# PSUM banks shared out anew: two for the score maxima and three for the dense steps

## The chip, the cores and the metric

The kernel runs on one core of one Trainium2 chip. The metric is the device time of one execution in microseconds (us); the kernel before was timed three times. The engines are TensorE (PE; its weight loads are PEld), VectorE (DVE), ScalarE (ACT), GpSimd (POOL) and SyncE (SP), which issues most DMAs. Each engine works through its own queue in order; they meet at semaphores only.

## The reference

One transformer block with modulated norms, for x of 8 batches x 1024 tokens x 256 features, in float32:

```
mod = (silu(c) @ wmod).reshape(8, 6, 1, 256); sa, ca, ga, sb, cb, gb = its six parts
ga, gb = sign times max(|.|, 0.25)
h = layernorm(x) * (1 + ca) + sa
x = x + ga * attention(h)     # 16 heads of 16, causal softmax; q, k, v, o: x@w.T + (x@a.T@b.T)/16
h = layernorm(x) * (1 + cb) + sb
x = x + gb * ffn(h)           # 4 experts, the best 2 of a softmax gate:
                              # sum_e w_e * relu(h@Wi.T + (h@A_e.T)@B_e.T) @ Wo.T
```

The softmax over 1024 keys is exact: for every query and head the maximum of its scores is found first, and then the scores are computed again with the maximum taken off inside the matmul.

## The kernel before

**Batches and plan.** `prologue_plan`, eight `body_plan`s and `epilogue_plan` are lists of steps, written out in Python. `walk` hands each list to every engine, so all engines meet the same steps in the same order; the function `run` of an engine says what it does for a step. A semaphore's target is the number of steps of a kind that the list held so far (`done`). A body works on the attention of one batch (`pre` and `lead`), the output projection, second norm, routing and feed-forward of the batch before (`post`), and the first norm of the next one (`ahead`). The first body has no `post`, the last no `pre`; the six between are called full batches here.

**Units.** A body has 4 groups of 4 heads with 12 units each; a unit is one block of 128 keys against up to 512 queries. Beside a unit's value product (`pv`, L911) TensorE is given the scores of the next unit (`qk`, L896), some maxima (`mx`, L880 and L884), and dense steps, spread by their cost.

**Maxima.** A `mx` step computes up to 512 scores a query, for one to four heads, into one bank of the PSUM tensor `mxs`; VectorE reduces them (L1311). A group has 39 such steps, a full batch 156. TensorE waits with `after(pe, max_free, done("mx") - MAX_BANKS + 1)` (L872): for the reduction of the step `MAX_BANKS` back. After the last, `ms` forms the negative maxima, and `nm` (L972) turns them.

**Dense steps.** All other products share the tensor `dense`. `DENSE` names the steps that take a bank; `with_banks` gives the banks out in turn, passing over one that a chain still holds. A chain is opened by one step and closed by a later one (`GOES_ON`): `pa`, `pj` (projection, L841); `va`, `vp` and `oa`, `op` (values, output, L849); `fa`, `fx`, `fb` (hidden layer, L855, L922, L928); `wa`, `w` (last product, L998, L936). `t1`, `t2`, `ct`, `ce`, `rb` are transposes (L861), `mt` one more (L967), `rt` and `rx` belong to the routing, `su` to the setup. A step that takes a bank waits until that bank's last user was emptied (`dense_free`, L944), by ScalarE (`t1`, `t2` L1082, `vp` L1094, `ct`, `mt` L1102, `rb`, `nm`) or VectorE (`pj` L1328, `ce`, `op`, `rx`, `fb` L1365, `w` L1374). The steps of `needs_all` (L346) wait until all banks were emptied. `fb` is finished only when ScalarE has applied the relu (L1076), and GpSimd adds its result to `hid` (L756).

**VectorE's own chains.** Beside reductions and evacuations VectorE does the norms (`ls`, `ln`) and the routing (`ro`), in pieces that stand in the plan between the maxima. Each piece is a row of small instructions, and TensorE's maxima wait behind them for their reductions.

PSUM has 8 banks: two for scores (`st`), one for `ov`, three for `mxs`, two for `dense`.

Of the kernel before, what the change touches and what calls it, by code (L numbers as in the profile page):

```python
# [32 lines left out]
P = 128  # L33
# [24 lines left out]
UNITS = attention_units()  # L58
NU = len(UNITS)
GROUPS = 4  # L60
MAX_BANKS = 3
SCORE_BANKS = 2
NM_UNIT = NU - 3
HALF_READ = (7, NU - 1)
# [3 lines left out]
def max_steps():  # L68

    steps = []  # L70
    for qt in range(8):
        if qt >= 4:
            steps += [(h, 1, qt, 0) for h in range(HG)]
        heads = {0: [4], 1: [2, 2] if qt < 4 else [2, 1, 1]}.get(qt % 4, [1] * HG)
        steps += [(sum(heads[:i]), n, qt, qt // 4) for i, n in enumerate(heads)]
    assert len(steps) % MAX_BANKS == 0
    return steps


# [248 lines left out]
def with_banks(plan, first):  # L328

    n, steps, open_at = first, [], {}  # L330
    for s in plan:
        bank = None
        if s[0] in DENSE:
            bank = n % 2 if n % 2 not in open_at.values() else 1 - n % 2
            assert bank not in open_at.values() and not (open_at and needs_all(s)), (s, open_at)
            n = bank + 1
        elif s in open_at:
            bank = open_at.pop(s)
        if s[0] in GOES_ON:
            open_at[GOES_ON[s[0]], *s[1:]] = bank  # L340
        steps.append((s, bank))
    assert not open_at
    return steps, n % 2


def needs_all(step):  # L346

    return step[0] in ("rt", "rx") or step[0:2] in (("su", 1), ("su", 5), ("ct", 0), ("oa", 0)) or step in (
        ("pa", "q", 0, 0), ("fa", 0, 0))


def walk(eng, batches, run, late=None, passes=(), until=None):

    counts = {}
    bank_next = [0]

    def phase(plan, it):
        steps, bank_next[0] = with_banks(plan, bank_next[0])
        held_back = []
        for s, bank in steps:
            def done(name, now=dict(counts)):
                return now.get(name, 0)
            if held_back and s[0] not in passes:
                run(*held_back.pop())
            if s[0] == late:
                held_back.append((s, done, it, bank))  # L370
            else:
                run(s, done, it, bank)
                if held_back and s[0] == until:
                    run(*held_back.pop())
            for n in tallied(s, bank):
                counts[n] = counts.get(n, 0) + 1
            if s[0] in ("mt", "rb"):
                counts["turned"] = counts["full"]
            if s[0] in ("vp", "rx"):
                counts[f"{s[0]} bank{bank}"] = counts[f"bank{bank}"]  # L380
        assert not held_back

    phase(prologue_plan(), -1)
    phase(body_plan(pre=True, post=False, lead=True, ahead=True), 0)
    for it in range(1, batches - 1):
        phase(body_plan(pre=True, post=True, lead=True, ahead=it + 2 < batches), it)
    phase(body_plan(pre=False, post=True, lead=False, ahead=False), batches - 1)
    phase(epilogue_plan(), batches)
# [8 lines left out]
def adaln_block(nc, x, wq, aq, bq, wk, ak, bk, wv, av, bv, wo, ao, bo, Wg, bg, Wi, Wo, A, Bm, c, wmod, out):  # L397
# [15 lines left out]
    with ExitStack() as ctx:  # L413
# [3 lines left out]
        def sem(name):  # L417
            return ctx.enter_context(nc.semaphore(name))
# [82 lines left out]
        st = ctx.enter_context(nc.psum_tensor("st", [P, SCORE_BANKS, HB], F32))  # L501
        ov = ctx.enter_context(nc.psum_tensor("ov", [P, HB], F32))
        mxs = ctx.enter_context(nc.psum_tensor("mxs", [P, MAX_BANKS, HB], F32))
        dense = ctx.enter_context(nc.psum_tensor("dense", [P, 2, HB], F32))

        def dense_bank(bank):

# [8 lines left out]

        def evacuated(eng, done):

            for i in range(2):
                after(eng, dense_free[i], done(f"bank{i}"))  # L520

        q_d, k_d = (nc.dram_tensor(f"{w}_parts_scratch", [2, P, 3, S], BF16, kind="Internal").ap() for w in "qk")
# [20 lines left out]
        norm2_ready = sem("norm2_ready")  # L543
        norm_chain = sem("norm_chain")
        dense_full = sem("dense_full")
        dense_free = [sem(f"dense_free{i}") for i in range(2)]
        base_full = sem("base_full")
        relu_done = sem("relu_done")
        part1_ready = sem("part1_ready")
# [42 lines left out]
        def _(sp):  # L592
# [20 lines left out]
            def run(step, done, it, bank):  # L613
# [15 lines left out]
                elif kind == "ps":  # L629
                    ot, later = a  # L630
                    sp.wait_ge(part3_ready, done("pj") - later)
                    for s in range(2):
                        for half in range(2):
                            after(sp, stack_in[s][half], done(f"rs{s}{half}") * ((2 * SPLIT + 1) * 16))
                    for dst, src in ((q_d, q_part), (k_d, k_part)):
                        sp.dma_start(dst[ot], src[:, ot, :, :]).then_inc(parts_out[ot], 16)
                elif kind == "rs":
                    slot, half, g = a
                    ot, lower = divmod(g, 2)
                    after(sp, scores_ready, done("qk"))  # L640
                    sp.wait_ge(parts_out[ot], done(f"ps{ot}") * (2 * 16))
                    rows = slice(lower * HG * DH, (lower + 1) * HG * DH)
                    cols = slice(half * HB, (half + 1) * HB)
                    sp.wait_ge(blank_out, 16)
                    sp.wait_ge(ones_ready, 2 * 16)
                    sp.dma_start(q_st[KS:KS + 2, slot, :, cols], blank_d.rearrange("r (j n) -> r j n", j=HG)
                                 ).then_inc(stack_in[slot][half], 16)
                    for s in range(SPLIT):
                        for dst, src, part in ((q_st, q_d, Q_PARTS[s]), (k_st, k_d, K_PARTS[s])):
                            heads = src[ot, rows, part, cols].rearrange("(j d) n -> d j n", j=HG)  # L650
                            sp.dma_start(dst[s * DH:(s + 1) * DH, slot, :, cols],  # L651
                                         heads).then_inc(stack_in[slot][half], 16)
                elif kind == "vs":
                    i = a[0]
                    for b in range(2):
                        after(sp, dense_free[b], done(f"vp bank{b}"))
                    rows = v_d[done("vs") // 4 % 2].rearrange("(t p) d -> p t d", p=P)
                    sp.dma_start(rows[:, 2 * i:2 * i + 2, :], v_rows[:, i % 2]).then_inc(v_out[i % 2], 16)
                elif kind == "vg":
                    g = a[0]  # L660
                    after(sp, pv_done, done("pv") - VG_UNIT - 1)
                    for i in range(2):
                        sp.wait_ge(v_out[i], 16 * done(f"vs{i}"))
                    sp.wait_ge(consts_ready, 7)
                    rows = v_d[done("vg") // GROUPS % 2].rearrange("(t p) d -> p t d", p=P)
                    for j in range(HG):
                        head = slice((HG * g + j) * DH, (HG * g + j + 1) * DH)
                        sp.dma_start(v_g[:, g % 2, :, j, 0:DH], rows[:, :, head]).then_inc(vg_in[g % 2], 16)
                elif kind == "nm":
                    sp.wait_ge(dense_free[bank], done(f"bank{bank}") + 1)  # L670
                    for j in range(HG):
                        sp.dma_start(q_st[KS:KS + 2, a[0], j, :], m_row[2 * j:2 * j + 2, :]).then_inc(m_row_in, 16)
                elif kind == "w":
                    half, t = a
                    sp.wait_ge(out_ready, done("w") + 2)
                    sp.dma_start(out_t[it - 1, 4 * half + t], ob[:, t % 2, :]).then_inc(out_done[t % 2], 16)
# [99 lines left out]
        def _(pe):  # L776
# [87 lines left out]
            def run(step, done, it, bank):  # L864
                kind, *a = step
                db, db_b = dense_bank(bank)
                if kind == "mx":
                    slot, h0, heads, qt, chunk = a
                    n = max_keys(qt, chunk)
                    k0 = chunk * HB  # L870
                    bank_m = max_steps().index(tuple(a[1:])) % MAX_BANKS
                    after(pe, max_free, done("mx") - MAX_BANKS + 1)  # L872
                    for part in range(1 + qt // 4):
                        pe.wait_ge(stack_in[slot][part], done(f"rs{slot}{part}") * ((2 * SPLIT + 1) * 16))
# [64 lines left out]
                elif kind in DENSE:  # L939
# [34 lines left out]
                    elif kind == "pa":  # L974
                        project(db, 0, *a)
                        return
                    elif kind in ("va", "oa"):
                        token_rows(db, 0, "vp" if kind == "va" else "op", *a)
                        return
                    elif kind == "rt":  # L980
# [131 lines left out]
        def _(dve):  # L1112
# [23 lines left out]
                setup_link(nc.vector.tensor_copy(eb_w[:, :, 5, :], eb_w[:, :, 0, :]))  # L1136

            def setup_gates():
                dve.wait_ge(dense_free[0], 2)
                dve.wait_ge(dense_free[1], 1)  # L1140
                setup_link(nc.vector.tensor_scalar_add(mod_t[:, :, 2:4], mod_t[:, :, 2:4], 1.0))
                setup_link(nc.vector.tensor_scalar_add(mod_t[:, :, 6:8], mod_t[:, :, 6:8], 1.0))
                setup_link(nc.vector.tensor_scalar(gate_sgn[0:NB, :], gate_raw[0:NB, :], 0.0, 2.0,
# [119 lines left out]
            def run(step, done, it, bank):  # L1263
# [32 lines left out]
                    norm_stats(x1, a[0])  # L1296
                elif kind == "ro":
                    if a[0] == 0:
                        for i in range(2):
                            after(dve, dense_free[i], done(f"rx bank{i}"))  # L1300
                        after(dve, dense_full, done("turned"))
                    route(done("routed"), a[0])
                elif kind == "mx":
# [2 lines left out]
                    if tuple(a[1:]) == max_steps()[0]:  # L1306
                        after(dve, negm_split, done("ms"))
                    dve.wait_ge(max_full, done("mx") + 1)
                    src = mxs[:, max_steps().index(tuple(a[1:])) % MAX_BANKS, 0:heads * n].rearrange("p (j k) -> p j k", k=n)
                    dst = negm[:, qt] if chunk == qt // 4 else negm_left[:, qt - 4]  # L1310
                    nc.vector.tensor_reduce(dst[:, h0:h0 + heads], src, axis=AX.X, op=ALU.max,  # L1311
                                            negate=True).then_inc(max_free, 1)
# [90 lines left out]
```

## Time and profile before

| | |
|---|---|
| Median of 3 runs | 1972.65 us (1972.18 to 1976.28) |
| The profiled execution | 1980.25 us, its span 1978.5 |
| TensorE matmuls busy | 1802.2 us, 91% of the span |
| VectorE, ScalarE, GpSimd busy | 62%, 48%, 27% |
| Granted TensorE clock, mean | 0.973 |
| Prologue; first body; a full batch; last body; epilogue | to 95 us; to 279; 229.1 each, to 1652; to 1862; to 1978.5 |

Busy TensorE time is the time that its matmuls are listed, and these are listed longer than the next one has to wait. In a timeline the brackets hold the idle time of the engine before an instruction, and what ended it; idle times of 0.15 us and less are not listed. A releaser is given by line: `DVE second L1365` is the evacuation of `fb`. Times in rows are us from the start of the span.

### The profile page before, as it was taken

The numbers are of one execution on the slowest core, as the hardware profiler recorded it, in microseconds if no ns is written. First come the engines' busy times: TensorE is split into PE (matmuls) and PEld (weight loads), VectorE is DVE, ScalarE is ACT, GpSimd is POOL, SyncE is SP. The second block draws the span as 40 slices with busy tenths as digits, with TensorE's granted clock in tenths as the row PEclk, the third lists the DMA queues.
The fourth block names the chain that finished last, engine by engine and source line by source line (L and its number), as shares of the span: only waits on it lengthen the run. The fifth ranks groups of instructions, "written<-read, shape, count | busy, mean of one in ns | idle before, by whom it ended". The sixth has DMA issues, their size and how long they took to land.

```text
span 1978.5 us, 31549 instructions
## 1 busy us (share of the span) xinstructions
PE 1802.2 (91%) x10868; PEld 942.1 (48%) x10868; DVE 1234.0 (62%) x2681; ACT 941.8 (48%) x1701; POOL 532.9 (27%) x833
## 2 busy tenths in 40 slices
PE   7698889999989999999989999899999999899868
PEld 5343344454544555454644545444554545344535
DVE  3676577657676567756686577766677555753131
ACT  2255465544555455544455445544455444544320
POOL 2112122322313222233223222133222232133223
PEclk9789899999999999999999999999999999899979
DMA  7613432313321313223323223213222222220000
GB/s 179 146 54 91 82 82 55 76 42 75 74 80 39 94 44 81 68 41 76 85 60 71 52 67 85 67 41 92 60 47 66 45 76 57 39 42 23 25 0 22
DMA packets 249862, 128.69 MB, mean 65 GB/s; under 512 B 158214, under 2 KB 244834, under 8 KB 249708
## 3 DMA queue, kind: packets, MB, share of 16 engines
q1 hardware_dynamic: 245564, 125.61, 26.4%
q10 hardware_dynamic: 4144, 1.07, 0.4%
q8 instruction: 92, 1.51, 0.3%
q14 instruction: 62, 0.51, 0.1%
HBM read 83.06 MB, written 41.97 MB: 63 GB/s over the span
## 4 chain that ended last, share of the span: by engine, by line
PE 71%; DVE 17%; ACT 5%; issue 3%; SPq 2%; DMA 2%; POOL 0%; POOLq 0%; DVEq 0%; ACTq 0%
PE dense L855 11%; PE ov L911 11%; PE st L896 10%; PE mxs L880 8%; PE dense L998 6%; PE dense L936 5%; PE dense L841 5%; PE dense L849 4%; DVE negm L1311 4%; DVE negm_left L1311 3%; PE dense L861 3%; PE mxs L884 2%; PE dense L928 2%; ACT probs L1046 2%; SPq L651 2%
## 5 line engine op out<-in xcount | busy, mean ns | idle before, releaser
L1046 ACT ACTIVATE probs<-st 128x512 f32<-128x512 f32 (+1 forms) x1216 | 672.6, 576 | 717.6 <-PE st L896 715.1
L1311 DVE TENSOR_REDUCE negm<-mxs 128x1 f32<-128x384 f32 (+4 forms) x736 | 444.9, 617 | 258.0 <-PE mxs L884 255.3
L896 PE MATMUL st<-q_st,k_st 98*128 98x512 bf16 (+3 forms) x1536 | 451.8, 332 | 24.8 <-ACT probs L1046 17.4
L880 PE MATMUL mxs<-k_st,q_st 96*128 96x512 bf16 (+3 forms) x1280 | 401.3, 324 | 34.9 <-DVE negm_left L1311 20.8
L1311 DVE TENSOR_REDUCE negm_left<-mxs 128x1 f32<-128x512 f32 x512 | 343.1, 687 | 141.7 <-PE mxs L880 140.6
L911 PE MATMUL ov<-probs,v_g 128*32 128x512 f32 (+3 forms) x3072 | 332.0, 505 | 1.4 <-POOL probs L743 1.4
L855 PE MATMUL dense<-c_t,wi_t 128*128 128x512 f32 x512 | 266.3, 606 | 12.3 <-DVE second L1365 11.6
L880 PEld LDWEIGHTS mxs<-k_st,q_st 96*128 96x128 bf16 x1280 | 123.4, 98 | 269.9 <-issue 103.4
L756 POOL TENSOR_TENSOR hid<-hid,second 128x512 f32<-128x512 f32 x128 | 161.8, 1266 | 305.3 <-DVE second L1365 305.3
L896 PEld LDWEIGHTS st<-q_st,k_st 98*128 98x128 bf16 x1536 | 142.4, 99 | 169.6 <-ACT probs L1046 71.0
L740 POOL TENSOR_TENSOR fence<-fence 128x1 f32<-128x1 f32 x256 | 51.5, 201 | 621.8 <-ACT probs L1046 621.8
L884 PE MATMUL mxs<-k_st,q_st 128*128 128x128 bf16 x1024 | 187.9, 224 | 11.1 <-DMA k_st<-k_parts_scratch 10.3
L1365 DVE SCALAR_TENSOR_TENSOR second<-dense,ratio_b 128x512 f32<-128x512 f32 x128 | 88.3, 690 | 136.9 <-PE dense L928 136.9
L743 POOL TENSOR_SCALAR_AFFINE_SELECT probs<-probs 128x512 f32<-128x512 f32 x256 | 163.3, 638 | 0.0
L841 PE MATMUL dense<-h_t,w_t 128*128 128x512 f32 x256 | 132.7, 608 | 9.3 <-DVE second L1365 7.4
L884 PEld LDWEIGHTS mxs<-k_st,q_st 128*128 128x128 bf16 x1024 | 94.4, 100 | 86.6 <-issue 32.7
L998 PE MATMUL dense<-wo_t,hid 128*128 128x256 f32 x512 | 122.0, 381 | 7.5 <-DVE second L1365 7.5
L911 PEld LDWEIGHTS ov<-probs,v_g 128*32 128x32 f32 x3072 | 60.9, 108 | 132.4 <-issue 99.7
L1076 ACT ACTIVATE hid<-dense 128x512 f32<-128x512 f32 x128 | 76.5, 598 | 96.0 <-PE dense L922 94.3
L936 PE MATMUL dense<-wo_t,hid 128*128 128x256 f32 x512 | 121.0, 379 | 0.0
L769 POOL TENSOR_TENSOR ob<-ob,x 128x256 f32<-128x256 f32 x64 | 47.2, 738 | 243.8 <-DVE ob L1374 243.8
L855 PEld LDWEIGHTS dense<-c_t,wi_t 128*128 128x128 f32 x512 | 87.4, 190 | 48.4 <-DVE second L1365 19.9
(165 smaller groups left out, 1700.8 us busy)
## 6 DMA issues: line engine op xcount, KB each, us to landing
q_st<-q_parts_scratch SPq DMA_DIRECT2D x384, 64.0 KB
k_st<-k_parts_scratch SPq DMA_DIRECT2D x384, 64.0 KB
q_parts_scratch<-q_part SPq DMA_DIRECT2D x16, 768.0 KB, 3.3
k_parts_scratch<-k_part SPq DMA_DIRECT2D x16, 768.0 KB, 5.2
xin<-in_L_attn_x SPq DMA_DIRECT2D x8, 1024.0 KB, 5.8
values_scratch<-v_rows SPq DMA_DIRECT2D x32, 256.0 KB, 2.1
v_g<-values_scratch SPq DMA_DIRECT2D x128, 64.0 KB, 3.9
x<-in_L_attn_x SPq DMA_DIRECT2D x16, 512.0 KB, 4.3
```

The costliest lines, as they stand in the source:

```text
L743: nc.gpsimd.affine_select(out=tri, in_=tri, compare_op=ALU.is_ge, fill=0.0, base=0, pattern=[[0, HG], [1, P]], channel_multiplier=-1).then ...
L756: nc.gpsimd.tensor_tensor(hid[:, ft, :], hid[:, ft, :], second[:, ft % 2, :], ALU.add).then_inc(hid_ready, 1)
L841: return nc.tensor.matmul(db[:, :], w_t[:, WNAMES.index(which), k, ot * P:(ot + 1) * P], h_t[:, k, half * HB:(half + 1) * HB], start=(k == ...
L855: nc.tensor.matmul(db[:, :], wi_t[:, k, ft * P:(ft + 1) * P], c_t[:, k, half * HB:(half + 1) * HB], start=(k == 0), stop=False)
L880: last = nc.tensor.matmul(mxs[:, bank_m, j * n:j * n + left], q_st[0:KS, slot, h0 + j, qt * P:(qt + 1) * P], k_st[0:KS, slot, h0 + j, k0:k ...
L884: last = nc.tensor.matmul(mxs[:, bank_m, j * n + left:(j + 1) * n], q_st[:, slot, h0 + j, qt * P:(qt + 1) * P], k_st[:, slot, h0 + j, qt * ...
L896: last = nc.tensor.matmul(st[:, score_bank(ch, kt, h0), j * n:(j + 1) * n], k_st[0:KS + 2, slot, h0 + j, kt * P:(kt + 1) * P], q_st[0:KS + ...
L911: last = nc.tensor.matmul(ov[32 * j:32 * j + 32, HB - n:HB], v_g[:, slot, kt, j, :], probs[:, par, j, 0:n], start=(kt == 0), stop=(kt == 4 ...
L936: last = nc.tensor.matmul(db[:, 0:D], hid[:, ft, t * P:(t + 1) * P], wo_t[:, ft, :], start=False, stop=(ft == FT - 1))
L998: nc.tensor.matmul(db[:, 0:D], hid[:, ft, t * P:(t + 1) * P], wo_t[:, ft, :], start=(ft == 0), stop=False)
L1046: nc.scalar.activation(probs[:, par, h0:h0 + heads, 0:n], st[:, score_bank(ch, kt, h0), 0:heads * n].rearrange("p (j q) -> p j q", q=n), A ...
L1311: nc.vector.tensor_reduce(dst[:, h0:h0 + heads], src, axis=AX.X, op=ALU.max, negate=True).then_inc(max_free, 1)
```

## The change

`mxs` gets two banks, `dense` three. `with_banks` gives out three banks in turn. The bank of a maximum follows from the count of maxima in place of its place in the group, since 39 is no multiple of 2. Before, `va` waited for `t1` by way of its bank; now it waits for the evacuation of the last `t1` on every bank. Waits on "all banks" have three parts in place of two. The order of the steps stays the same on every engine, and so does each instruction that computes.

```diff
-MAX_BANKS = 3
+MAX_BANKS = 2
+DENSE_BANKS = 3
...
@@ with_banks
-            bank = n % 2 if n % 2 not in open_at.values() else 1 - n % 2
-            assert bank not in open_at.values() and not (open_at and needs_all(s)), (s, open_at)
+            bank = next(i % DENSE_BANKS for i in range(n, n + DENSE_BANKS) if i % DENSE_BANKS not in open_at.values())
+            assert not (open_at and needs_all(s)), (s, open_at)
...
-    return steps, n % 2
+    return steps, n % DENSE_BANKS
@@ walk
-            if s[0] in ("vp", "rx"):
+            if s[0] in ("vp", "rx", "t1"):
                 counts[f"{s[0]} bank{bank}"] = counts[f"bank{bank}"]
@@ adaln_block
-        dense = ctx.enter_context(nc.psum_tensor("dense", [P, 2, HB], F32))
+        dense = ctx.enter_context(nc.psum_tensor("dense", [P, DENSE_BANKS, HB], F32))
...
@@ evacuated; SyncE, step vs; VectorE, step ro
-            for i in range(2):
+            for i in range(DENSE_BANKS):
...
@@ TensorE, step mx
-                    bank_m = max_steps().index(tuple(a[1:])) % MAX_BANKS
+                    bank_m = done("mx") % MAX_BANKS
@@ TensorE, steps va and oa
+                        if kind == "va":
+                            for i in range(DENSE_BANKS):
+                                after(pe, dense_free[i], done(f"t1 bank{i}"))
                         token_rows(db, 0, "vp" if kind == "va" else "op", *a)
...
@@ VectorE, setup_gates
-                dve.wait_ge(dense_free[0], 2)
-                dve.wait_ge(dense_free[1], 1)
+                for i in range(DENSE_BANKS):
+                    dve.wait_ge(dense_free[i], 1)
```

## Rows read from the trace of the kernel before

**Rows 1.** The page: busy time by engine; the chain that ended last.
```profile
PE 1802.2 (91%) x10868; PEld 942.1 (48%) x10868; DVE 1234.0 (62%) x2681; ACT 941.8 (48%) x1701; POOL 532.9 (27%) x833
...
PE 71%; DVE 17%; ACT 5%; issue 3%; SPq 2%; DMA 2%; POOL 0%; POOLq 0%; DVEq 0%; ACTq 0%
```
**Rows 2.** Waits of TensorE, 279.3 to 1652 us: total, times, longest.
```profile
PE mxs L880 <- DVE negm_left L1311: 11.8, 17, 1.2
...
PE dense L855 <- DVE second L1365: 9.1, 18, 0.6
PE dense L841 <- DVE second L1365: 7.4, 12, 0.7
PE dense L998 <- DVE second L1365: 6.2, 6, 1.2
...
PE dense L861 <- ACT low_st L1102: 1.9, 6, 0.3
PE dense L861 <- ACT c_t L1082: 1.6, 6, 0.3
```
**Rows 3.** Timeline of TensorE, 801 to 816 us: start, length, instruction, [idle before].
```profile
804.63 0.39 PE L880 MATMUL mxs<-k_st,q_st 96*128 96x512 bf16 x1 [0.34 <-DVE negm_left L1311]
...
806.83 0.39 PE L880 MATMUL mxs<-k_st,q_st 96*128 96x512 bf16 x1 [1.25 <-DVE negm_left L1311]
...
808.36 0.38 PE L880 MATMUL mxs<-k_st,q_st 96*128 96x512 bf16 x1
...
808.79 1.02 PE L841 MATMUL dense<-h_t,w_t 128*128 128x512 f32 x2
810.28 0.39 PE L880 MATMUL mxs<-k_st,q_st 96*128 96x512 bf16 x1 [0.46 <-DVE negm_left L1311]
```
**Rows 4.** Timeline of TensorE and VectorE around the second `fa`.
```profile
822.08 0.38 PE L896 MATMUL st<-q_st,k_st 98*128 98x512 bf16 x1
822.11 0.69 DVE L1365 SCALAR_TENSOR_TENSOR second<-dense,ratio_b 128x512 f32<-128x512 f32 x1 [0.98 <-PE dense L928]
...
822.85 1.13 PE L855 MATMUL dense<-c_t,wi_t 128*128 128x512 f32 x2 [0.40 <-DVE second L1365]
```
**Rows 5.** Waits of TensorE, the whole span.
```profile
PE dense L855 <- DVE second L1365: 11.6, 22, 0.8
...
PE dense L998 <- DVE second L1365: 7.5, 8, 1.2
```
**Rows 6.** Timeline of VectorE, 795 to 816 us.
```profile
806.09 0.68 DVE L1311 TENSOR_REDUCE negm_left<-mxs 128x1 f32<-128x512 f32 x1
...
809.53 2.48 DVE L1311 TENSOR_REDUCE negm_left<-mxs 128x1 f32<-128x512 f32 x4
```
**Rows 7.** Timeline of VectorE and TensorE around 859 us.
```profile
859.24 1.29 DVE L1311 TENSOR_REDUCE negm_left<-mxs 128x1 f32<-128x512 f32 x2 [1.15 <-PE mxs L880]
...
859.48 0.39 PE L884 MATMUL mxs<-k_st,q_st 128*128 128x128 bf16 x4
...
859.99 0.39 PE L880 MATMUL mxs<-k_st,q_st 96*128 96x512 bf16 x1
```
**Rows 8.** Timeline of TensorE in the first batch.
```profile
106.71 0.61 PE L880 MATMUL mxs<-k_st,q_st 96*128 96x512 bf16 x1 [1.99 <-DVE negm L1311]
```
**Rows 9.** Prologue: busy times, clock and DMA of a stretch; timeline of TensorE.
```profile
62.60:72.10 9.50, 9.06 (x44) 5.48 (x44) 8.07 (x15) 1.76 (x3) 1.15 (x1) 0.50 0.44 120
...
71.21 1.29 PE L880 MATMUL mxs<-k_st,q_st 96*128 96x512 bf16 x3
```
**Rows 10.** Timeline of TensorE and ScalarE, 28 to 36 us.
```profile
32.79 3.45 PE L849 MATMUL dense<-w_t,h_t 128*128 128x256 f32 x11
33.04 0.78 ACT L1082 ACTIVATE h_t<-dense,mod 128x512 f32<-128x512 f32 x1 [0.54 <-PE dense L861]
```
**Rows 11.** Busy time of PE, PEld, DVE, ACT, POOL (instructions), clock, DMA.
```profile
577.40:580.70 3.30, 3.30 (x7) 1.15 (x6) 3.17 (x8) 1.74 (x3) 0.00 (x0) 0.50 0.54 50
806.60:809.90 3.30, 2.98 (x9) 1.17 (x9) 3.16 (x9) 1.73 (x4) 0.00 (x0) 1.00 0.85 80
```

More of the change, by code:

```diff
@@ L75, in max_steps @@
         steps += [(sum(heads[:i]), n, qt, qt // 4) for i, n in enumerate(heads)]
-    assert len(steps) % MAX_BANKS == 0
     return steps
@@ L545, in adaln_block @@
         dense_full = sem("dense_full")
-        dense_free = [sem(f"dense_free{i}") for i in range(2)]
+        dense_free = [sem(f"dense_free{i}") for i in range(DENSE_BANKS)]
         base_full = sem("base_full")
@@ L654, in run @@
                     i = a[0]
-                    for b in range(2):
+                    for b in range(DENSE_BANKS):
                         after(sp, dense_free[b], done(f"vp bank{b}"))
@@ L1298, in run @@
                     if a[0] == 0:
-                        for i in range(2):
+                        for i in range(DENSE_BANKS):
                             after(dve, dense_free[i], done(f"rx bank{i}"))
@@ L1308, in run @@
                     dve.wait_ge(max_full, done("mx") + 1)
-                    src = mxs[:, max_steps().index(tuple(a[1:])) % MAX_BANKS, 0:heads * n].rearrange("p (j k) -> p j k", k=n)
+                    src = mxs[:, done("mx") % MAX_BANKS, 0:heads * n].rearrange("p (j k) -> p j k", k=n)
                     dst = negm[:, qt] if chunk == qt // 4 else negm_left[:, qt - 4]
```

## Prediction

> **What bounds the kernel now.** I read the page first, then the waits of TensorE, then the timelines of TensorE and VectorE where those waits lie. On the page TensorE's matmuls cover 91% of the span and hold 71% of the chain that ended last, VectorE 17% of it [rows 1]. So TensorE, which works through one written order of steps, sets the time. It loses time only where the step at the head of its queue waits, and everything behind that step (scores, dense steps, maxima) is late with it. The change alters two of these waits: a dense step waits until its bank was emptied, a maximum until VectorE has reduced an earlier maximum. The reader is to see both in the waits of the six full batches, 279 to 1652 us [rows 2]: 9.1 us before `hidden` (L855), 7.4 before `project` (L841) and 6.2 before L998, each ended by the evacuation of L1365; 1.6 and 1.9 before transposes (L861), ended by ScalarE; 11.8 before maxima.
>
> The view counts too little: a 512-column matmul is listed 0.38 us long, but two of them leave within 0.43, from 808.36 to 808.79 [rows 3]. In one case a score matmul starts at 822.08, so `fa` could follow at 822.30; it starts at 822.85, 0.05 after its bank was emptied, 0.55 late with 0.40 listed [rows 4]. I add 0.16 to each listed wait.
>
> **The dense steps: what goes.** The `fa` of 822.85 gets the bank that L1365 is still emptying. With three banks it waits for the step three back, done some 6 us before. The same holds for the others of rows 2. What is late now and would not be:
> - `fa`: 9.1 + 18 x 0.16 = 12.0
> - `pa`: 7.4 + 12 x 0.16 = 9.3
> - `wa`: 6.2 + 6 x 0.16 = 7.2
> - fourth `t2`: 1.6 + 6 x 0.16 = 2.6
>
> Together 31 us in six batches. Waits too short for the view (third `ct`, under 0.2 in each batch) add 1. The whole span holds four more `fa` and two more `wa` than the six batches, 2.5 + 1.3 + 6 x 0.16 = 4.8 [rows 2, 5]: the last batch. In the epilogue `fa`, `t2` and `rb` wait under 0.5 each; I take 1.2. Sum of the dense side: -38. Ends: 0, if other waits take the place, and -41, if the `rb` waits (1.9 + 6 x 0.16) go as well, which I leave in for a reason given below. What is next late? VectorE starts the first maximum after each of these waits as soon as it is computed, so its work moves up with TensorE; scores wait for ScalarE in few places. `wa` 1,0 is followed by `w` 1,0, whose seventh weight block needs GpSimd's last addition; it gets there 0.3 us after that, so nothing is given back.
>
> **The maxima: what is added.** A maximum waits for the reduction two steps back instead of three. Where VectorE keeps up, that has ended long before. It bites where VectorE has a backlog.
>
> *Routing* (801 to 817 us in one full batch, and so in each). TensorE's maxima start at 804.63, 806.83, 808.36 and 810.28, three of them after a wait [rows 3]. The reduction two steps before the first of these ends at 806.77; four more follow from 809.53, 0.60 apart, the first ending at 810.22 [rows 6]. With two banks, VectorE's times unchanged:
> - 804.63 waits for 806.77: 806.84, 2.2 later
> - 806.83 comes 0.88 behind it, after the value product: 807.72, 0.9 later, its old wait being used up
> - 808.36 waits for 810.22: 810.28, 1.9 later
> - the `pj` of 808.79 then runs 0.86, so 810.28 becomes 811.57, 1.3 later
>
> TensorE leaves with 1.3. The two `mt` behind it feed copies on ScalarE that run without pause up to `rb`, so banks freed for `mt` 1 and `rb` 1 gain nothing; a slack of 0.15 before `fa` 0,0 remains: +1.15. A wait costs the largest of a run, not the sum, since VectorE does not slow down: that is the choice on which the forecast rests. Ends for this stretch: 0 and 5.3 (the last rival).
>
> *Two shorter runs.* At 859.48 the reduction two back is the first of the pair at 859.24 and ends at 859.93; the next maximum waits for the second, 860.53, in place of 859.99 [rows 7]: +0.6. Near 933 us, where the next batch is normalised, the same working gives +0.53. A wait near 777, under 0.12, is covered by the wait of `nm` behind it.
>
> Per full batch 1.15 + 0.6 + 0.53 = 2.3; six batches, the last of them without the 933 case: +13.2. The last batch has the first two, 0.6 each: +1.2.
>
> *First batch.* VectorE is behind from 100 to 115 us; TensorE's longest wait there is listed with 1.99 [rows 8]. By the same working it leaves with +1.0; three later runs leave 0.4, 1.2 and 0.6, and what is left over 0.3 goes into waits for DMA and `nm`: +3.5, with 0 and 12 as ends (12 if nothing is covered).
>
> *Prologue.* 39 maxima, bound by VectorE. At full clock a maximum is ready 0.05 + 0.39 + 0.04 = 0.48 us after the reduction two back, VectorE needs 0.60 for one [rows 6], so nothing is lost. From 62.6 to 72.1 the granted clock is 0.50, the 1.2 GHz level; a maximum takes 0.43 to issue and some 0.63 until it is ready [rows 9], 0.73 in all, and a setup step of 0.85 stands between some: +1.8, ends 0 and 4.
>
> **The added waits.** `va` now waits for all four `t1`. Behind it on TensorE stand `vp` and all projections. It matters in the prologue alone: L849 starts at 32.79, the last `t1` is emptied at 33.82 [rows 10]. That `t1` itself starts some 0.5 us sooner, so +0.5; a setup step gains 0.2: +0.3. In later batches these `t1` are long done. The third wait before steps that need all banks, on SyncE before `vs` and on VectorE before `ro`, is met when the other two are: 0, at most 0.05 each.
>
> **The clock.** Long waits let the clock fall. In the batch shown the routing stretch holds 1.00; in one of the six it is at 0.50 for 3.3 us [rows 11]. That costs 1.65 at most; part of it is spent waiting, and I take 1.0. The waits there grow to 2.0 and 1.0 us, so I take two more falls: +2; ends 0 and 10.
>
> Sum: -38 + 13.2 + 1.2 + 3.5 + 1.8 + 0.3 + 2 = -16. The profiled execution took 1980.25 (span 1978.5 and 1.75 around it): 1964.3. The median is 1972.65, 7.6 lower; the same -16 gives **1957**.
>
> **The rivals.** *The maxima lose nothing* (10%). If VectorE's backlog moves up by what TensorE gains, only the prologue's and first batch's waits stay: -38 + 5 = -33, 1940. For it: two banks still let a reduction run beside the next maximum. Against: in the routing stretch the reductions follow each other without a pause [rows 6]. The Trainium skill, "Perfetto Trace Analysis", section "Matmuls", asks that independent groups rotate through different banks, so that an evacuation overlaps the next group's matmuls; two banks do, and by that rule this is the outcome. The trace does not bear it out: a reduction ends 2.2 us after the step that would need its bank [rows 3, 6].
>
> *The clock falls in every batch* (16%). The remaining falls, and longer ones: +8, so -8, 1965. For it: one batch of six does already, and in the first batch a matmul is listed with 0.61 in place of 0.38 after the wait of 1.99 [rows 8]. Against: in the batch shown a wait of 1.25 passes at full clock [rows 3, 11]. The Trainium skill, "TensorE: Matmul & The Clock Gate", section "A second HAM failure mode: psum-queue depth-cycling", says that short idle times between matmul groups that cycle through banks can make the clock swing between its levels; that speaks against this change, and the one batch that fell agrees.
>
> *The gain is given back* (13%). A `fa` that starts sooner meets a busy ScalarE, or waits for VectorE at `nm` and `t2`. If half of the 31 is lost: -0.5, 1972. Against: VectorE is idle when those waits end.
>
> *Slower* (11%). A waiting maximum also holds up the dense steps and scores that feed VectorE; VectorE runs dry and does not catch up, so every late step is paid, not the largest of a run. Place: the 13 maxima from 800.8 to 814 us. Price: 13 x 0.60 = 7.8, less the 2.5 waited now (0.34 + 1.25 + 0.46 + 3 x 0.16 [rows 3]): 5.3 in place of 1.15, +4.1 a batch, +25 in six, and some 10 more in the prologue and first batch: -16 + 35 = +19, 1992. It decides once the extra passes 2.7 us a batch (16 over six). For it: by my own working VectorE idles 0.6 us before the reduction of 810.28. Against: it has caught up at 815.
>
> **How the numbers follow.** Forecast 50%, its own range 1948 to 1966. The range of eight in ten takes in the first rival nearly whole, and the second and third: 1939 to 1975. Less than 0.2%, 4 us, cannot be told from no change. Faster: the forecast, the first rival, nearly all of the second, a little of the third: 0.78. Same: the rest of these, 0.11. Slower: the last, 0.11.
>
> **What would show it.** The waits of L855, L841 and L998 on L1365 should be gone; the wait of L880 on VectorE should grow from 11.8 us to between 20 and 28 in the six batches; the maximum after the four-head step in routing should wait about 1.8 us; a full batch should last 226.5 us in place of 229.1. I am wrong if `fa` waits for ScalarE instead, if VectorE idles before reductions throughout the routing stretch, or if the clock drops there in each batch.

## The result and the profile after

The kernel after takes 1966.56 us (median of 16 runs, 1961.99 to 1972.62) against 1976.71 for the kernel before beside it (16 runs, 1972.18 to 1981.42): ratio 0.9948, 95% interval 0.9939 to 0.9957. That is 10.2 us between the medians, or 0.5%, faster. The forecast was 1957, 16 us faster; the measurement lies inside its range of 1939 to 1975, and 0.6 us above the narrower range of 1948 to 1966 that the forecast gave for itself.

The page after, busy time by engine. TensorE has the same 10868 matmuls and 0.6 us less listed work than before [rows 1]; what changed is when they could start.

```profile
span 1963.3 us, 31621 instructions
...
PE 1801.6 (92%) x10868; PEld 943.5 (48%) x10868; DVE 1239.0 (63%) x2681; ACT 939.6 (48%) x1701; POOL 530.5 (27%) x833
```

To see where the time went, one step that occurs once per batch is enough: the routing product `rt` (L983, after it L986). The summary of one line in the timeline gives the shortest, median and longest matmul in ns and then the first and last start; it stands here for before and for after:

```profile
L983 PE MATMUL dense<-c_t,rout_t x128: 379/379/637, 329.4 to 1891.6; 128*32 128x256 f32 x128
```

```profile
L986 PE MATMUL dense<-c_t,rout_t x128: 376/379/634, 341.2 to 1878.1; 128*32 128x256 f32 x128
```

The timeline has the sixth `rt`, that of the sixth full batch, in before and in after:

```profile
1475.90 1.07 PE L983 MATMUL dense<-c_t,rout_t 128*32 128x256 f32 x16 [0.51 <-DVE rest L1328]
```

```profile
1473.42 1.07 PE L986 MATMUL dense<-c_t,rout_t 128*32 128x256 f32 x16 [0.56 <-issue]
```

| Stretch | before | after | change |
|---|---|---|---|
| start to the first `rt` | 329.4 | 341.2 | +11.8 |
| five periods of a full batch, to the sixth `rt` | 1146.5 | 1132.2 | -14.3 |
| to the last `rt` (last batch, start of the epilogue) | 415.7 | 404.7 | -11.0 |
| to the end of the span | 86.9 | 85.2 | -1.7 |

A full batch went from 229.3 to 226.4 us; the forecast was 226.5. The prologue and first batch lost twice what was forecast: the first scores start at 93.19 in before and 100.89 in after, 7.7 us later, and the first full batch is 12.1 later (a maximum at the border starts at 279.22 and 291.32), so the first batch adds 4.4. The third row gained more than forecast, on which more below. The two profiled spans differ by 15.2, the medians by 10.2: the profiled execution of before (1980.25) is 3.5 above its median, that of after (1965.01) 1.5 below.

Waits of TensorE in the six full batches of the kernel after (total, times, longest):

```profile
PE mxs L880 <- DVE negm_left L1314: 15.0, 19, 1.8
...
PE mxs L884 <- DVE negm_left L1314: 4.1, 12, 0.6
...
PE dense L855 <- ACT ratio_b L1107: 1.7, 4, 0.5
```

The waits of L855, L841 and the last product on the second evacuation (9.1, 7.4 and 6.2 us in [rows 2]) have no row any more. In their place the maxima wait more: 15.0 at L880 and 4.1 at L884 in place of 11.8. The prediction expected the wait at L880 to grow to between 20 and 28; even with L884 it is 19.1, a little under that. The 1.7 before `fa` 0,0 is the `rb` wait, moved there: it was left in the sum for that reason.

The routing stretch of the batch shown in [rows 3]. First a maximum ahead of it, in before and then in after; then the four maxima of [rows 3], which are 810.75, 811.65, 814.20 and 816.25 here:

```profile
800.83 0.38 PE L880 MATMUL mxs<-k_st,q_st 96*128 96x512 bf16 x1
```

```profile
804.81 0.38 PE L880 MATMUL mxs<-k_st,q_st 96*128 96x512 bf16 x1
...
810.75 0.39 PE L880 MATMUL mxs<-k_st,q_st 96*128 96x512 bf16 x1 [1.68 <-DVE negm_left L1314]
...
811.65 0.39 PE L880 MATMUL mxs<-k_st,q_st 96*128 96x512 bf16 x1
...
814.20 0.61 PE L880 MATMUL mxs<-k_st,q_st 96*128 96x512 bf16 x1
...
816.25 0.38 PE L880 MATMUL mxs<-k_st,q_st 96*128 96x512 bf16 x1
```

Ahead of the stretch the two timelines are 3.98 apart; the four maxima are 6.12, 4.82, 5.84 and 5.97 later than in before, so they lost 2.1, 0.8, 1.9 and 2.0 there. The prediction had 2.2, 0.9, 1.9 and 1.3. The fourth is larger because the clock fell just then, as in the routing of three more full batches (from 1037.6, 1262.9 and 1491.6 us); in before, one of six had it [rows 11]. The row gives busy times and instructions of PE, PEld, DVE, ACT and POOL, then the granted clock, DMA share and GB/s:

```profile
812.40:815.70 3.30, 3.28 (x6) 0.95 (x5) 2.96 (x6) 1.58 (x3) 0.00 (x0) 0.50 0.45 38
```

Now the prologue, in the same view; the row of before continues [rows 9]:

```profile
72.10:82.00 9.90, 7.76 (x50) 3.93 (x48) 9.90 (x19) 2.35 (x4) 0.00 (x0) 1.00 0.56 120
```

```profile
62.60:74.50 11.90, 9.33 (x43) 5.40 (x43) 9.04 (x16) 1.75 (x3) 1.15 (x1) 0.50 0.47 124
74.50:93.60 19.10, 16.80 (x67) 8.33 (x67) 15.16 (x25) 3.56 (x6) 0.00 (x0) 0.50 0.64 138
```

In TensorE's timeline the maxima begin with L884 and are followed by `nm` (L972), again in before and in after:

```profile
62.63 0.61 PE L884 MATMUL mxs<-k_st,q_st 128*128 128x128 bf16 x4 [5.51 <-DMA k_st<-k_parts_scratch]
...
87.86 0.61 PE L972 MATMUL dense<-ident_b,m_w 128*8 128x128 bf16 x8 [2.15 <-DVE m_w L1320]
```

```profile
62.66 0.61 PE L884 MATMUL mxs<-k_st,q_st 128*128 128x128 bf16 x4 [6.70 <-DMA k_st<-k_parts_scratch]
...
95.17 1.01 PE L972 MATMUL dense<-ident_b,m_w 128*8 128x128 bf16 x8 [1.54 <-DVE m_w L1323]
```

Both kernels begin the maxima at the same time and at 0.50 of the clock (1.2 GHz); in after the clock had been there for longer (0.50 over 58.0 to 62.6, where before has 0.93). With three banks the clock is at 1.00 (2.4 GHz) from 72.1 on and VectorE is busy without a pause (9.90 of 9.90). With two banks TensorE stands still more in the first part (9.33 busy of 11.90, before 9.06 of 9.50), the clock stays at 0.50 through all 39 maxima, and VectorE is busy for only 15.16 of 19.10: it waits for TensorE. The stretch takes 32.5 us in place of 25.2. How much of that belongs to the part that the prediction had at 0.50 is read from VectorE's timeline, at the reduction of the four-head maximum behind it, in before and in after:

```profile
73.69 0.68 DVE L1311 TENSOR_REDUCE negm<-mxs 128x4 f32<-128x512 f32 x1
```

```profile
75.78 0.68 DVE L1314 TENSOR_REDUCE negm<-mxs 128x4 f32<-128x512 f32 x1
```

Up to there two banks cost 2.1 us; the other 5.2 of the 7.3 come behind it, where before has 1.00 and after 0.50.

### The profile page after: what moved, and what is told of

The parts are those of the page before. It is cut to its first block and busy times, and to the rows that moved or that the text cites. A ratio compares the mean times of both kernels' runs of the same rounds, so it can differ in the third digit from the quotient of the medians.

```text
span 1963.3 us, 31621 instructions
## 1 busy us (share of the span) xinstructions
PE 1801.6 (92%) x10868; PEld 943.5 (48%) x10868; DVE 1239.0 (63%) x2681; ACT 939.6 (48%) x1701; POOL 530.5 (27%) x833
## 5 line engine op out<-in xcount | busy, mean ns | idle before, releaser
L880 PE MATMUL mxs<-k_st,q_st 96*128 96x512 bf16 (+3 forms) x1280 | 408.1, 329 | 47.0 <-DVE negm_left L1314 26.7
L880 PEld LDWEIGHTS mxs<-k_st,q_st 96*128 96x128 bf16 x1280 | 124.0, 98 | 300.8 <-DVE negm_left L1314 98.6
L855 PE MATMUL dense<-c_t,wi_t 128*128 128x512 f32 x512 | 263.9, 601 | 3.3 <-ACT ratio_b L1107 2.4
L884 PE MATMUL mxs<-k_st,q_st 128*128 128x128 bf16 x1024 | 188.8, 225 | 14.9 <-DMA k_st<-k_parts_scratch 9.1
L884 PEld LDWEIGHTS mxs<-k_st,q_st 128*128 128x128 bf16 x1024 | 93.6, 100 | 90.6 <-issue 25.3
L841 PE MATMUL dense<-h_t,w_t 128*128 128x512 f32 x256 | 134.1, 613 | 1.1 <-ACT v_rows L1097 0.8
L855 PEld LDWEIGHTS dense<-c_t,wi_t 128*128 128x128 f32 x512 | 89.3, 191 | 33.3 <-issue 20.1
```

Source lines behind the costliest of these rows:

```text
L841: return nc.tensor.matmul(db[:, :], w_t[:, WNAMES.index(which), k, ot * P:(ot + 1) * P], h_t[:, k, half * HB:(half + 1) * HB], start=(k == ...
L855: nc.tensor.matmul(db[:, :], wi_t[:, k, ft * P:(ft + 1) * P], c_t[:, k, half * HB:(half + 1) * HB], start=(k == 0), stop=False)
L880: last = nc.tensor.matmul(mxs[:, bank_m, j * n:j * n + left], q_st[0:KS, slot, h0 + j, qt * P:(qt + 1) * P], k_st[0:KS, slot, h0 + j, k0:k ...
L884: last = nc.tensor.matmul(mxs[:, bank_m, j * n + left:(j + 1) * n], q_st[:, slot, h0 + j, qt * P:(qt + 1) * P], k_st[:, slot, h0 + j, qt * ...
```

## Experiments

Theory: in the batches the change does what the prediction worked out, and most of the surplus loss is the prologue's, where two banks leave the clock at 0.50. The rivals stand with each run. The code of the edits is abridged; `...` marks what is left out.

**The maxima's side alone.** The kernel before with two banks for the maxima; the third stays unused.

```
-MAX_BANKS = 3
+MAX_BANKS = 2
...
-bank_m = max_steps().index(tuple(a[1:])) % MAX_BANKS
+bank_m = done("mx") % MAX_BANKS
...
```

> Two banks for the maxima and still two for the dense steps, the eighth bank unused: the maxima's side of the change alone. Theory: it costs what the profile after shows where no dense step waited before: 7.7 us in the prologue, 4.4 in the first batch, some 2.3 in each of six full batches (13.7), 1.2 in the last, so 20 to 30 us above the kernel before, about 2002; the dense bank alone is then worth about 35. Rival A (VectorE never runs dry between maxima, so two banks are enough outside the prologue): 8 to 12 us above, about 1987, and the dense bank is worth only about 20. Rival B (every late maximum is paid in full): 45 us or more above, about 2025.

Measured: ratio 1.0148 (1.0131 to 1.0165), which is 29 us slower than before (31 by the medians: 2007.11 against 1976.13). Its first and sixth `rt` in the timeline, and its waits in the six full batches (L879, L854, L840 and L997 are L880, L855, L841 and L998 of before):

```profile
342.82 1.07 PE L982 MATMUL dense<-c_t,rout_t 128*32 128x256 f32 x16 [0.51 <-DVE rest L1327]
...
1501.09 1.07 PE L982 MATMUL dense<-c_t,rout_t 128*32 128x256 f32 x16 [0.51 <-DVE rest L1327]
```

```profile
PE mxs L879 <- DVE negm_left L1310: 14.9, 19, 1.7
...
PE dense L854 <- DVE second L1364: 9.1, 18, 0.6
...
PE dense L840 <- DVE second L1364: 5.4, 12, 0.6
...
PE dense L997 <- DVE second L1364: 3.5, 6, 0.6
```

A full batch takes (1501.09 - 342.82) / 5 = 231.65 us, 2.34 more than before; the prediction had 2.3 from three runs of maxima. The 2.34 is not these maxima alone: in the routing of four of the six batches the clock fell (from 360.5, 824.7, 1056.8 and 1288.9 us; in before of one), which the prediction priced apart, and the other way the three dense waits are shorter here than in [rows 2], 18.0 us in place of 22.7, so the maxima's delay takes the place of some of them. Rival A falls, since a full batch does lose, and B, since not every late step is paid. The waits of the dense steps are back, if a little shorter. What the third dense bank is worth is the difference from the kernel after: 1.0148 - 0.9948 is 39.5 us, and 231.65 - 226.45 = 5.2 in a full batch. The prediction had 38, and 32 / 6 = 5.3.

**The third bank lent to the maxima in the prologue.** The sharing becomes a state of the plan: a marker step says from where on the third dense bank counts to the maxima. A step that takes that bank over waits for its last user of the other kind.

```
+plan = [("shared", False)] if not post else []   # first batch on: two and three
...
 def with_banks(plan, first):
...
+    if s[0] == "shared": shared_by_maxima = s[1]; continue
+    if s[0] == "mx": bank = m % (MAX_BANKS + (shared_by_maxima and SHARED not in open_at.values())); m = bank + 1
-    bank = next(i % DENSE_BANKS for i in range(n, n + DENSE_BANKS) ...)
+    banks = DENSE_BANKS - shared_by_maxima
+    bank = next(i % banks for i in range(n, n + banks) ...)
...
```

> The kernel after, but the third dense bank is lent to the maxima for the prologue alone (three and two there, two and three from the first batch on). Theory: the prologue's extra 7.7 us come from two banks there: its length goes back to about 89, the granted clock is back at 1.00 by about 72, and the whole takes 7 to 8 us less than the kernel after, about 1959. Rival (51 us at half clock in the profiled run were luck of one execution, and the median of the kernel after holds little of it): within 2 us of the kernel after, about 1966.

Measured: 1962.66 us, ratio 0.993 (0.9917 to 0.9943).

Busy times and clock of a stretch, and TensorE's timeline at both ends of the maxima:

```profile
72.00:85.30 13.30, 10.23 (x66) 5.11 (x66) 13.30 (x25) 3.57 (x6) 0.00 (x0) 1.00 0.79 116
```

```profile
62.42 0.61 PE L903 MATMUL mxs<-k_st,q_st 128*128 128x128 bf16 x4 [5.03 <-DMA k_st<-k_parts_scratch]
...
87.53 0.61 PE L993 MATMUL dense<-ident_b,m_w 128*8 128x128 bf16 x8 [2.15 <-DVE m_w L1344]
```

The prologue is back: 25.1 us from first maximum to `nm`, the clock at 1.00 from 72 on, VectorE busy without a pause. In time the gain over the kernel after is 0.0018, 3.6 us, half of what was expected. In its profile the first `rt` starts at 333.7 (in after 341.2), so 7.5 are there up to that point, and at the sixth it is 9.8 ahead:

```profile
1463.59 1.07 PE L1007 MATMUL dense<-c_t,rout_t 128*32 128x256 f32 x16 [0.51 <-DVE rest L1352]
```

At the last `rt` (1874.3, in after 1878.1) only 3.8 are left, and its span is 3.8 shorter: in the two profiles the rest is lost between the sixth and the last `rt`. The clock falls of that stretch, shown below, are of that size; that the timed runs lose it there too is not shown.

**Extra work while TensorE waits for the first stacks.** Is the clock low because TensorE stood still before the first maximum?

```
...
 after(pe, max_free, done("mx") - MAX_BANKS + 1)
+if done("mx") == 0:
+    for i in range(14):
+        nc.tensor.matmul(st[:, 0, :], w_t[:, 0, 0, 0:P], h_t[:, 0, 0:HB], start=True, stop=True)
...
```

> The kernel after with 14 extra matmuls of 128x512 f32 into a bank of st that nobody reads yet, put in the prologue while TensorE waits 6.7 us for the first stacks (from 55.9 on; 14 x 0.44 = 6.2 us at full clock). They add work and no result. Theory (the low clock costs the prologue its 7.7 us, and it falls because TensorE stands still before the first maximum): the clock stays at 1.00 into the maxima, the maxima take what three banks took or less, and the kernel gets 5 to 8 us faster than the kernel after, about 1960. Rival C (the round trip over two banks is the cost, whatever the clock): no gain, 0 to 1 us slower. Rival D (the clock falls again a little later, between the maxima): 1 to 3 us faster.

Measured: 1972.08 us, ratio 0.9976 (0.9963 to 0.9989), some 5.5 us slower than the kernel after. One such matmul has two listed parts and takes twice what was assumed, so the 14 ran to 67.4 and held up the first maximum by 4.8 us (busy times and clock by stretch):

```profile
55.90:67.40 11.50, 11.50 (x28) 5.02 (x27) 1.85 (x6) 0.34 (x1) 0.60 (x1) 1.00 0.45 126
67.40:79.00 11.60, 8.83 (x45) 4.42 (x43) 9.49 (x16) 1.76 (x3) 1.16 (x1) 0.66 0.48 116
79.00:97.60 18.60, 16.33 (x67) 8.23 (x66) 14.68 (x25) 3.57 (x6) 0.00 (x0) 0.50 0.56 117
```

TensorE was busy and at 1.00 up to the first maximum, and the clock fell all the same once the maxima ran over two banks, and stayed at 0.50. So neither the idle time before them nor the lower clock of the kernel after there (0.50 over 58.0 to 62.6) is what holds it down, and the part of the theory that said so falls. Rival D told what the clock would do; its gain of 1 to 3 us was 0.8 (31.7 us from the first maximum, 67.47, to `nm`, 99.19), and the delay more than uses it up.

**Extra work between the maxima.** One matmul behind each of the prologue's 39 maxima, into a bank that nobody reads yet:

```
...
 last.then_inc(max_full, 1)
+if it < 0:
+    nc.tensor.matmul(st[:, 0, 0:256], k_st[0:KS, slot, h0, 0:P], q_st[0:KS, slot, h0, 0:256],
+                     start=True, stop=True)
...
```

> The kernel after with one extra matmul of 96x256 bf16 into a bank of st that nobody reads yet behind each of the prologue's 39 maxima: TensorE works where it waited for VectorE. Adds work and no result: 39 x 0.21 = 8 us at half clock, 4 us at full. Theory (the clock stays at half because TensorE does too little between maxima over two banks): the clock is back at 1.00 by about 75, and the prologue gets 2 to 6 us shorter than that of the kernel after. Rival (the clock does not answer to it): it stays at 0.50 through the maxima, and the prologue gets 3 to 8 us longer.

Measured: 1966.86 us, ratio 0.9955 (0.994 to 0.997): as the kernel after. The profiled execution, 1974.24 us, is the longest of the six, 7.4 above their median; the rows below are from it. The timeline at both ends of the maxima, and busy times and clock:

```profile
63.92 0.61 PE L884 MATMUL mxs<-k_st,q_st 128*128 128x128 bf16 x4 [8.09 <-DMA k_st<-k_parts_scratch]
...
92.09 0.61 PE L975 MATMUL dense<-ident_b,m_w 128*8 128x128 bf16 x8 [1.44 <-DVE m_w L1326]
```

```profile
75.60:90.70 15.10, 13.11 (x92) 6.79 (x92) 14.66 (x26) 3.57 (x6) 0.00 (x0) 1.00 0.83 175
93.90:124.60 30.70, 23.57 (x102) 8.86 (x103) 19.71 (x58) 11.04 (x20) 3.11 (x8) 0.50 0.10 10
```

Two banks as in the kernel after and 39 matmuls more, and the stretch takes 28.2 us in place of 32.5: the clock is at 1.00 and VectorE busy for 14.66 of 15.10. So of the 7.3 us that two banks cost there, 4.3 come back with the clock; the other 3 stay with the two banks and the extra matmuls, which this run does not tell apart. In this execution the gain is lost again before the first `rt`: that starts at 342.5, later than in the kernel after (341.2) by just the 1.3 us by which the maxima began later. On the way the clock is at 0.50 from 93.9 to 124.6; the kernel after is low there for the most part too (0.50 over 93.9 to 109.2, 0.72 over 109.2 to 124.6), so that stretch alone need not be all of it. Why the clock falls there, and where the other five executions lose the gain, was not settled.

**The kernel after again**, beside the next two:

> The kernel after itself, unchanged, beside the next two: whether its prologue at half clock (51.2 us at 0.50 in the first profile) is its rule or one execution's luck. Theory (two banks leave the clock at half): the clock is at 0.50 from about 60 to the last of the prologue's maxima again and the prologue takes 95 to 97 us; about 1966. Rival (luck): the clock is back by about 75 and the prologue takes 90 to 92.

Measured, on another chip than the four runs above: 1971.05 us against 1978.86 for the kernel before, ratio 0.9956 (0.9944 to 0.9968). The prologue's clock and busy times repeat themselves (and in the run with two and two banks it was at 0.50 over 61.7 to 92.7); the rival falls.

```profile
62.60:74.50 11.90, 9.37 (x44) 5.45 (x44) 9.13 (x16) 1.76 (x3) 1.15 (x1) 0.50 0.44 119
74.50:93.60 19.10, 16.76 (x67) 8.27 (x67) 15.09 (x26) 3.56 (x6) 0.00 (x0) 0.50 0.76 141
```

**The bank lent in the first batch too**, to the maxima:

```
...
-plan = [("shared", False)] if not post else []
+plan = [("shared", False)] if post else []
...
```

> The third dense bank is lent to the maxima in the prologue and in the first batch (three and two there), from the first full batch on two and three. Theory: the first batch's extra 4.4 us come from its maxima over two banks, since it has no dense work but projections: its length goes back to about 184, and the whole takes 3 to 5 us less than with the loan in the prologue alone, about 1958. Rival (the first batch lost by clock falls that come later or sooner whatever the banks): no change from the loan in the prologue alone, about 1962.

Measured: 1956.1 us, ratio 0.9886 (0.9873 to 0.9899), some 14 us under the kernel after measured beside it (0.9956), and by the ratios 8.7 under the loan in the prologue alone (0.993, on the other chip), where 3 to 5 were expected. The first `rt` starts at 325.6, 8.1 sooner than with the loan in the prologue alone, though the kernel before and the last kernel below, which share alike up to there, have 329.4 and 329.5. So the first batch's loss is that of its maxima over two banks, and it is 4 to 8 us. The lower end is the likelier: this execution is without a stretch at 0.50 that the other two have (191.6 to 201.8 us in before). The last kernel below, then this one:

```profile
193.10:203.30 10.20, 10.03 (x46) 4.08 (x44) 4.79 (x8) 5.42 (x10) 1.55 (x4) 0.50 0.58 103
```

```profile
193.10:203.30 10.20, 7.51 (x60) 3.29 (x60) 6.66 (x12) 4.26 (x9) 3.10 (x8) 1.00 0.56 81
```

The sixth and the last `rt` of this kernel, and those of the kernel after:

```profile
1456.64 1.07 PE L1007 MATMUL dense<-c_t,rout_t 128*32 128x256 f32 x16 [0.56 <-issue]
...
1865.87 1.93 PE L1007 MATMUL dense<-c_t,rout_t 128*32 128x256 f32 x16 [0.96 <-ACT c_t L1106]
```

```profile
1876.79 1.93 PE L986 MATMUL dense<-c_t,rout_t 128*32 128x256 f32 x16 [0.96 <-ACT c_t L1085]
```

They bear on another point. Behind the sixth `rt` this kernel shares its banks as the kernel after does, and yet needs 409.2 us to the last one where that needed 403.4 (1876.79 - 1473.42, from row to row). In its epilogue the clock was at 0.50 for a while (first row, this kernel); at the same distance from the end it was at 1.00 in the kernel after (second row), and at 0.50 in the kernel with extra work between the prologue's maxima, whose banks are shared just as in the kernel after (third row):

```profile
1835.50:1845.70 10.20, 8.37 (x29) 6.91 (x30) 0.68 (x2) 2.45 (x5) 0.00 (x0) 0.50 0.17 55
```

```profile
1846.50:1856.70 10.20, 6.58 (x57) 4.47 (x55) 1.15 (x3) 3.23 (x6) 1.50 (x3) 1.00 0.26 79
```

```profile
1855.20:1865.40 10.20, 8.43 (x29) 6.94 (x30) 0.68 (x2) 2.39 (x5) 0.00 (x0) 0.50 0.17 56
```

Of this difference 3.8 us lie between the last value product (1834.54 here, 1849.25 in after) and the last `rt`, where this fall is; it comes and goes with the sharing unchanged. The rest arises early in the last batch, at a wait for the key stacks `k_st` (1.79 us here, 0.68 in after) with another fall behind it; whether the sharing decides that one was not settled. So 4 to 6 us of this stretch move with the clock, and the 11.0 of the table above need not all be the change's.

**The bank lent in the routing stretch as well**: in each later batch it goes to the maxima for units 13 to 15.

```
+SHARED_UNITS = (13, 16)
...
+if post and u in SHARED_UNITS:
+    plan.append(("shared", u == SHARED_UNITS[0]))
...
```

> As the kernel with the loan in the prologue and the first batch, and in every later batch the third dense bank goes to the maxima for units 13 to 15, the routing stretch, in which the dense steps are two projections, one value step and one context step. Theory: the waits of 0.2 to 1.8 us there fall away, with them the clock falls behind them (four of six batches), and a full batch takes 1 to 2 us less: 224 to 225 for 226.2; the whole 6 to 11 us less than the kernel without this loan, about 1950. Rival (the routing chain holds VectorE, and PE meets the same delay behind it whatever the banks): no change, within 2 us.

Measured: 1949.1 us (1948.72 to 1949.87), ratio 0.985 (0.9837 to 0.9863), the fastest of all: 30 us under the kernel before and some 21 under the kernel after (0.9956, measured beside it); by the ratios it is 7 under the kernel without this loan, where 6 to 11 were expected. A full batch takes (1455.90 - 329.5) / 5 = 225.3 us, where that kernel has (1456.64 - 325.6) / 5 = 226.2.

```profile
795.17 0.39 PE L902 MATMUL mxs<-k_st,q_st 96*128 96x512 bf16 x1 [0.34 <-DVE negm_left L1338]
...
797.37 0.39 PE L902 MATMUL dense<-k_st,q_st 96*128 96x512 bf16 x1 [1.24 <-DVE negm_left L1338]
...
798.89 0.38 PE L902 MATMUL mxs<-k_st,q_st 96*128 96x512 bf16 x1
...
800.81 0.39 PE L902 MATMUL mxs<-k_st,q_st 96*128 96x512 bf16 x1 [0.46 <-DVE negm_left L1338]
...
1455.90 1.07 PE L1010 MATMUL dense<-c_t,rout_t 128*32 128x256 f32 x16 [0.56 <-issue]
```

The four maxima stand to each other as in [rows 3], wait for wait, one of them in the bank lent (`dense`). The rival falls: VectorE's backlog is the same, and a third bank takes TensorE past it. The gain is 0.9 in a full batch, a little under what was expected: where the bank is handed back, in unit 16, two maxima wait again (0.23 and 0.40 us, at 802.01 and 804.26). The clock falls in routing are fewer, as expected, but not all gone: one batch of six (from 1022.5 us), where the kernel without this loan has three (from 343.9, 1023.1 and 1248.4) and the kernel after four.

## Why the prediction held, point by point

- *The dense steps, -38.* Held. All the waits named are gone, and only the `rb` waits, which the sum had left standing, stand before `fa` 0,0 on ScalarE (1.7 us). The size is 39.5 by the two ratios, taken beside two banks for the maxima, where the waits to be saved were 18.0 us listed and not 22.7; the prediction had worked it out with three.
- *The maxima in full batches, 13.2.* Held: single maxima within 0.1 where the clock did not fall. The 2.34 us a batch against 2.3 is in part luck, since it holds four clock falls and takes the place of some dense waits; the sum of both terms and the clock, 226.4 against 226.5 for a batch, is the firmer test. The choice that a wait costs the largest of a run, not the sum, decided this: VectorE did catch up, and the rival "slower" with 25 us in these batches is refuted by the period of 226.4.
- *The prologue, +1.8.* This is the step that failed. It was worked out for 62.6 to 72.1 at the clock of 0.50, where 2.1 us measured bear it out, and took for granted that the clock rises at 72 as it did with three banks ("At full clock a maximum is ready ... so nothing is lost"). It did not rise; the loss is 7.3 us from first maximum to `nm`, and the bound of 4 for this term was too low for the same reason.
- *The first batch, +3.5.* Somewhat more, inside its ends of 0 and 12: 4.4 by the first scores and the first full batch, 4 to 8 by lending the bank.
- *The added wait of `va`, +0.3.* The wait is there, 1.4 us before the first `va`, but nothing is left of it: the first maximum starts at 62.66 in place of 62.63, when its stacks arrive.
- *The clock in routing, +2.* Three falls of six were counted on, four came, and the period of a full batch agrees within 0.1.
- *The last batch and the epilogue, -4.8 + 1.2 - 1.2.* The profiled gain is larger, but 4 to 6 us of that stretch move with the clock, so these rows can't size it.
- *The base.* 1957 was 16 under a median of three runs, 1972.65; over 16 runs the same kernel has 1976.71. Of the 9.6 us between 1957 and 1966.56, 4.1 are that; the other 5.5 are about what the prologue and first batch lost beyond the forecast (11.8 to the first `rt`, 5.6 forecast).

Of the rivals, "the clock falls in every batch" gave 1965, next to the measurement, for a reason that did not hold: the batches were as fast as forecast, and the clock's price was paid once, in the prologue. The Trainium skill, "TensorE: Matmul & The Clock Gate", section "A second HAM failure mode: psum-queue depth-cycling", warns that cycling through banks with short idle times can make the clock swing between its levels; the trace agrees that such a pattern costs clock, though here it was not a swing but 0.50 throughout the prologue's maxima (62.6 to 93.6).

## What to carry to other kernels

How many banks a stage needs is read from that stage: find the step that has a backlog in front of its consumer, move its wait by one bank, and count the largest delay of each run; where the answer differs between stages, lend a bank by the plan instead of dividing for the whole kernel (here -1.5% in place of -0.5%). Where a stretch already runs at the low clock, do not take its rise for granted: an edit that makes TensorE wait more in it can keep the clock down, and the price was 7.3 us for 39 maxima here, 2.1 by the banks at the low clock and the rest behind the point at which the clock had risen before.

## What the runs showed of the hardware

39 added matmuls made the prologue's maxima 4.3 us shorter (32.5 to 28.2), since TensorE was granted 1.00 in place of 0.50; the whole kernel gained nothing by it (1966.86 against 1966.56), and in the profiled execution a stretch at 0.50 followed, 93.9 to 124.6. And keeping TensorE busy at 1.00 right up to the first maximum (55.9 to 67.4) did not keep the clock up behind it (0.66 over 67.4 to 79.0, then 0.50).
